# Block 0's one-hot columns, one table to an instruction in place of two

### What does this kernel compute?

```python
e = jnp.stack([tbl_0[ids[:, 0]], ..., tbl_31[ids[:, 31]]], axis=1)     # (2048, 32, 128)
dot = jnp.einsum('bnd,bmd->bnm', e, e)
flat = dot[:, iu, ju]                    # pairs above the diagonal
h = jnp.concatenate([flat, dense_ctx], axis=1)
h = jnp.maximum(h @ W_top1 + b_top1, 0.0)
h = jnp.maximum(h @ W_top2 + b_top2, 0.0)
y = h @ W_top3
```

### What was edited?

In block 0, an instruction that compared the rows of both tables of a pair (125 partitions by 512) becomes two that take one table each (125 by 256). Where only one table has the chunk, there was one instruction 256 wide and there still is one. The columns written, the order of the places, the waits and the one signal for each unit stay. Blocks 1 to 7 are untouched.

```diff
                         ones = onehot[0:RP, (at + slot) % RING, j0 - 2 * i:2, :]
                         rows = row_sb[0:RP, j0:j1, :]
                         if k == 0:
-                            inst = nc.vector.tensor_scalar(ones, rows, float(c), None, ALU.is_equal)
+                            for j in range(j1 - j0):
+                                inst = nc.vector.tensor_scalar(ones[:, j], rows[:, j], float(c), None, ALU.is_equal)
```

### Where does the old version spend its time?

The page is one execution under the profiler, slowest core; times in us unless marked ns, Lnnn a source line. Parts: engine busy times, 40 slices in busy tenths (PEclk is TensorE's granted clock), DMA queues, the critical chain, the costliest instruction groups (busy, mean ns, idle before and its releaser), DMA issues.

```text
span 444.4 us, 15302 instructions
## 1 busy us (share of the span) xinstructions
PE 403.8 (91%) x6556; PEld 366.4 (82%) x6556; DVE 276.1 (62%) x848; ACT 127.5 (29%) x265; POOL 310.4 (70%) x324
## 2 busy tenths in 40 slices
PE   2698889999999999999999999999999999999575
PEld 1687788888988898888988899888988899898475
DVE  2997677993299545993299545993299545930000
ACT  2735322213321332223321332223321331224111
POOL 4787777777777777777777777777777777777000
PEclk9998999999999999999999999999999999999888
DMA  8977632733237232743236232743236231623230
GB/s 214 232 194 200 227 103 55 167 105 96 64 103 149 73 97 53 162 111 90 65 100 155 65 100 53 163 108 89 66 100 153 67 100 54 147 57 103 39 72 2
DMA packets 54163, 48.34 MB, mean 109 GB/s; under 512 B 42888, under 2 KB 43208, under 8 KB 54000
## 3 DMA queue, kind: packets, MB, share of 16 engines
q1 hardware_dynamic: 26728, 24.48, 20.2%
q0 software_dynamic: 10240, 20.99, 18.6%
q10 hardware_dynamic: 17160, 2.42, 3.4%
HBM read 39.40 MB, written 8.58 MB: 108 GB/s over the span
## 4 chain that ended last, share of the span: by engine, by line
PE 62%; DVE 25%; DMA 5%; SPq 2%; ACTq 2%; issue 1%; ACT 1%
PE looked L565 26%; DVE onehot L353 18%; PE hidden L604 14%; PE dots L594 11%; PE trans L578 6%; PE hidden L611 5%; DVE onehot L350 2%; DMA place<-tbl 2%; DVE low L326 2%; DMA first_rows_sb<-first_rows 2%; SPq L222 2%; ACTq L222 2%; PE hidden L619 1%; DVE dots_sb L361 1%; DMA pairs<-spread 1%
## 5 line engine op out<-in xcount | busy, mean ns | idle before, releaser
L291 POOL DMA_INDIRECT gathered<-tbl,rows_all x320 | 310.2, 969 | 101.7 <-issue 95.1
L565 PE MATMUL looked<-onehot,high 125*128 125x256 f32 x816 | 210.7, 296 | 17.0 <-DVE onehot L353 6.5
L353 DVE TENSOR_SCALAR_CACHE_REDUCE onehot<-row_sb 125x512 fp32r<-125x512 f16 (+1 forms) x364 | 219.5, 670 | 0.5
L565 PE MATMUL looked<-onehot,low 125*128 125x256 f32 x816 | 201.9, 285 | 0.0
L565 PEld LDWEIGHTS looked<-onehot,high 125*128 125x128 f32 x816 | 158.0, 194 | 26.0 <-DVE onehot L353 12.4
L565 PEld LDWEIGHTS looked<-onehot,low 125*128 125x128 f32 x816 | 158.4, 194 | 0.0
L449 ACT COPY embT<-looked 128x256 f32<-128x256 f32 x96 | 33.0, 393 | 140.5 <-PE looked L565 136.3
L441 ACT COPY embT<-trans 128x512 f32<-128x512 f32 x80 | 47.1, 589 | 67.7 <-PE trans L578 42.2
L604 PE MATMUL hidden<-pairs,place 128*128 128x256 f32 (+1 forms) x288 | 64.6, 375 | 0.4 <-DMA pairs<-spread 0.3
L594 PEld LDWEIGHTS dots<-embT 128*32 128x32 f32 x4096 | 46.3, 112 | 18.5 <-issue 11.7
L361 DVE COPY dots_sb<-dots 128x512 f32<-128x512 f32 x16 | 11.1, 691 | 79.6 <-PE dots L594 79.6
(11 more groups left out here) (30 smaller groups left out, 73.2 us busy)
## 6 DMA issues: line engine op xcount, KB each, us to landing
spread<-dots_sb SPq DMA_DIRECT2D x62, 128.0 KB
row_sb<-lookup_rows SPq DMA_DIRECT2D x14, 384.0 KB, 3.7
gathered<-tbl,rows_all POOLq DMA_INDIRECT x320
place<-tbl SPq DMA_DIRECT2D x9, 448.0 KB
pairs<-spread SPq DMA_DIRECT2D x56, 32.0 KB
pairs<-spread ACTq DMA_DIRECT2D x56, 32.0 KB
place<-tbl SPq DMA_DIRECT2D x3, 560.0 KB
place<-w SPq DMA_DIRECT2D x1, 1024.0 KB
```

Of the source, the lines that this page charges most:

```text
L291: nc.gpsimd.indirect_dma_start(out=gathered[:, n % SLOTS, j, :], out_offset=None, in_=tables[f], in_offset=bass.IndirectOffsetOnAxis(ap=ro ...
L353: inst = nc.vector.tensor_scalar(ones, rows, float(c), None, ALU.is_equal, ALU.add, accum_out=marks[0:RP, mark:mark + 1])
L565: inst = nc.tensor.matmul(looked[i % BANKS][:, j - 2 * i, :], part[0:RP, cols], onehot[0:RP, place, j - 2 * i, :], start=(c == 0 and j == ...
```

### How fast was the old version?

| | |
|---|---|
| median of 3 runs | 448.16 us (443.98 to 449.18) |
| profiled execution, its own time | 446.17 us |
| its span | 444.4 us |
| PE busy | 403.8 us (91%) |
| VectorE (DVE) busy | 276.1 us (62%) |
| ScalarE (ACT) busy | 127.5 us (29%) |
| GpSimd (POOL) busy | 310.4 us (70%) |

### What was predicted before the run?

VectorE's low parts and one-hot columns, with two table loads, were taken to bound the first 51 us; 1.4 us for 24 splits and 0.2 us for four gave 1.6 us, passed on whole: 449.7 us, range 446.5 to 452.5 us.

### Faster or slower?

New time over old: 1.013, so slower.

| | before | after |
|---|---|---|
| median of 22 runs | 447.33 us (442.87 to 451.21) | 450.71 us (446.99 to 453.02) |
| profiled execution, its own time | 446.17 us | 452.04 us |
| its span | 444.4 us | 449.5 us |
| VectorE busy | 276.1 us, 848 instructions | 280.5 us, 898 instructions |
| TensorE busy | 403.8 us | 403.1 us |

The ratio is 1.013, 95% interval 1.0106 to 1.0153: slower by 1.3%, clear of noise. The comparison leaves out a kernel's runs that lie over 1.5% above its fastest, here the highest of the kernel before alone, so this ratio is larger than that of the two medians (450.71 / 447.33 = 1.008). With all 44 runs kept the means are 446.94 and 450.57 us, 3.6 us apart.

What follows compares the result with a forecast made beforehand.

Steps and rivals of the forecast that it cites:

- what bounds the stretch: First 51 us: VectorE's low parts and one-hot columns, and two table loads waiting for a low part; TensorE only follows.
- which splits count: Block 0: 24 ahead of table 9's low part, 1.4 us; four ahead of TensorE's 40 matmuls, 0.2 us; others in idle time.
- the price of a split: VectorE in block 0: two narrow instructions cost 0.06 us more than one wide one, 0.41 against 0.35 us.
- the sum: Block 0's added time on the path: 1.4 us for 24 splits and 0.2 us for four, 1.6 us in all.
- The step that failed: After block 0's splits: TensorE and all later blocks start 1.6 us later, and the shift reaches the end whole.
- the rival that they would take the shift up: Later stages meet waits on stores and gathers in another order, absorbing the shift: some 447.5 us; no separate chance given.

Runs made afterwards that it cites:

- second form of the later weights: Changed kernel, weight load moved behind the first store of dot products and ScalarE's wait for it to where block 1 begins: 449.65 us, ratio 1.0091 to the kernel before.

### Why was the prediction right about the place and wrong about the size?

**The main cause.** In block 0 VectorE's one-hot columns and low parts set when TensorE can go on, and the change makes that way 2.74 us longer (from the first one-hot column to the last pair's first matmul 38.46 us, before 35.72 us). TensorE then reaches its first dot products in another relation to its own code: a page of code that had started 4.4 us after the last pair's first matmul started 7.2 us after it, and TensorE stood still for 1.87 + 1.60 us where it had stood 0.85 us, 2.5 us more in that stretch. Together 5.25 us by the first y, of which 0.50 us were hidden by an earlier start, and 5.1 us of span. The changed kernel executed once more had the same two gaps, 1.87 and 1.60 us. The longer way is shown by experiment. That the two gaps cost 2.5 us is read from these traces alone: no timed run isolates it, and with the weights loaded later, where both kernels had one short gap, the times with and without the splits were still 3.4 us apart (462.65 and 459.27 us), as much as the two medians here.

**Right: what bounds the stretch, and which splits count.** The forecast had 24 splits ahead of the low part that lets a table load go, and four ahead of the last pair's matmuls, on the path, and the others in idle time. With pairs 3 to 5 alone split (26 splits) the last pair began 35.70 us after the first one-hot column, as before; with pairs 0 to 2 alone split (24 splits) 37.80 us after it. The timed runs are too coarse to say so: 448.12 against 446.83 us and 449.48 against 447.86 us, both intervals of the ratio with 1 in them.

**Too small by a third: the price of a split.** The forecast took 0.06 us for two narrow instructions in place of a wide one. Measured are 0.349 us for a wide one, 0.217 us for a narrow one, 0.434 us for two: 0.085 us a split, and 2.4 us for the 28 on the path where the sum had 1.6 us. The forecast had the narrow ones as what was left of a stretch with eight wide ones in it: a small difference of large numbers. If the time grows evenly with the width, 2 x 0.217 - 0.349 = 0.085 us is what every instruction costs whatever its width. The Trainium skill says, under "VectorE: DVE Perf Modes", The TRN2 errata, that instructions with operands in SBUF pay a fixed extra latency each; these two widths agree with a fixed cost.

**Not in the sum: the table loads.** The two loads that wait for a low part took 5.00 and 4.90 us in place of 4.78 and 4.77 us, 0.35 us. The same kernel executed once more had 4.67 and 4.25 us, so this part is scatter as far as these traces go.

**The step that failed: that TensorE, once free, runs on as before, and the shift reaches the end unchanged.** The later blocks did just that, with a period of 50.0 us before and after, so the rival that they would take the shift up didn't come true. But the first dot products of block 0 didn't. Instead of the 0.85 us of before, TensorE waited there 1.87 + 1.60 us for pages of its code (a page is one packet of the instruction queue), 2.5 us of the 5.1 us of span that no term of the sum had. The dot products are so short (64 of them in 0.8 us) that they use up a page, 254 instructions, in 2.24 us (58.49 to 60.73 us after), and it took 2.3 to 2.9 us from the start of a page's packet until TensorE went on. The row to be seen was in the trace of before: an idle time of 0.85 us released by "issue", in the middle of a run of equal matmuls. It says that TensorE lives there on its code's arrival. The page ahead of that one came in time, but with little to spare: it started at 50.6 us, and TensorE reached it at about 54.4 us, if it begins behind the same 41 dot products as after (53.86 us and 41/128 of 1.82 us).

**Why the page was late stays open.** The load of the layers' weights, under way at that time, isn't needed for it: with this load moved behind the first store of dot products the changed kernel had the page 7.1 us after the last pair's first matmul and gaps of 1.32 and 1.02 us when ScalarE's wait for the weights was moved too, and 3.6 us after it and one gap of 0.66 us when that wait stayed. With the load of block 1's row numbers moved away instead, the page came 3.9 us after the matmul and one gap of 0.76 us was left. In the three late executions this load went ahead of the page, so it is the likeliest cause, but one execution alone supports it. The load is issued 2.6 us after the last pair's first matmul in the late executions, 2.0 us where the last pair isn't split, and in two executions with 2.6 us the page was in time all the same. So the last pair's splits, free on VectorE's way, may have had a part in it, and what decides the order stays open. With the row-number load moved the time, 450.21 us against 446.95 us for the kernel before, did not fall with the gaps. In its profiled execution TensorE's granted clock was at half in the last pair, which took back 1.5 us; the same happened once in the kernel before, without a split.

**The clock after the gaps cost little.** These are the windows of the changed kernel's trace, with the columns window, length, busy us of TensorE, of its weight loads, VectorE, ScalarE and GpSimd, granted clock, DMA share and GB/s:

```profile
56.00:58.00 2.00, 0.61 (x43) 0.45 (x41) 0.00 (x0) 0.58 (x1) 1.54 (x2) 1.00 0.27 66
58.00:60.00 2.00, 1.51 (x95) 1.31 (x95) 0.00 (x0) 0.58 (x1) 1.55 (x2) 0.99 0.29 72
60.00:62.00 2.00, 0.73 (x37) 0.59 (x37) 0.00 (x0) 0.58 (x1) 1.39 (x3) 0.50 0.15 35
62.00:64.00 2.00, 1.67 (x33) 1.60 (x33) 0.99 (x2) 0.00 (x0) 1.70 (x2) 0.50 0.28 72
64.00:66.00 2.00, 2.00 (x11) 2.00 (x11) 2.00 (x7) 0.00 (x0) 1.39 (x3) 0.50 0.46 127
```

After 4 us with 2.12 us of work TensorE gets 1.2 GHz in place of 2.4 GHz from 60 to 66 us, and 16 matmuls take 3.7 us in place of 2.2 us. The Trainium skill says, under "TensorE: Matmul & The Clock Gate", Part 1, that the gate follows how busy TensorE has been; this stretch agrees. But from the last gap's end to VectorE's copy of the dot products are 82.14 - 62.33 = 19.81 us, and before 76.81 - 57.58 = 19.23 us: 0.58 us, and 0.57 us are made good by the first y (43.62 us from there against 44.19 us). Before, TensorE had waited for one-hot columns in that stretch (0.66 us ahead of the second unit); after, its slower first unit gave VectorE the time to have them ready.

**The rise in the median (3.4 us) is smaller than that of the spans (5.1 us).** Another execution of the kernel before shows a part of why: TensorE lost 1.5 us by half clock in the last pair, its first two blocks waited for a gather (3.98 us on the chain of waits), and its first y came at 121.85 us, so VectorE's way isn't always the longest one there. And from the y of the sixth block to the end it took 68.9 us in that execution and 73.2 us in the first, a difference of 4 us in one kernel. Both executions of the changed kernel took 73.6 us. Whether the change also makes the short end rarer, which would be a part of the rise in the median, no run shows. How often the page is late over the timed runs isn't known, as only profiled executions show it. That the forecast time of 449.7 us lies only 1.0 us under the measured 450.71 us is partly luck: it was added to 448.16 us, the median of three runs, where 22 runs have 447.33 us, and the rise was forecast as 1.6 us and is 3.4 us.

### What carries over to other kernels?

Splitting an instruction that stands on the path costs its fixed part for each piece, here 0.085 us of a 0.349 us instruction; take that price from two widths that each stand in a long run of their own, not from what is left of a mixed one. Then count only the pieces ahead of the last wait that they feed: 26 of these 50 left the start of the last pair where it was. And where a run of very short matmuls shows an idle time by "issue" in the profile before, treat a shift of even two microseconds as a risk there, because a page of code may then come late, as it did in both executions of this changed kernel.

### What did the runs show of the hardware that wasn't expected?

- A page of TensorE's code (one packet of 0.02 MB) let TensorE go on 2.9 us after its packet started in the two gaps of the changed kernel, and 2.3 to 2.9 us after it in the others. Dot products with 32 columns used a page up faster (2.24 us) than the next one came, so a gap of 0.60 to 0.99 us stayed in every trace in which the first page was in time.
- The page can be late with little other traffic: the trace with the gaps of 1.32 and 1.02 us had a DMA share of 37% (19.1 + 16.6 + 0.9) over the 6 us around it.
- The granted clock fell to half in different places in executions of nearly the same program: at 60 to 66 us after the two gaps, at 48 to 51 us with the row-number load moved, and at 45 to 48 us in one of two executions of the kernel before. TensorE had worked 2.1 and 1.3 us of the 4 us ahead of the first two. That doesn't settle when the clock falls: in the second form of the later weights the changed kernel worked 1.2 us between 44 and 48 us and had the full clock from 48 us on.
